# Recurrent mixer with product-key experts: low-place one-hot rows made on TensorE and ScalarE, and output sums over both channel halves in one product

## The chip, the cores and the metric

One Trainium2 chip, one program on all 8 cores. Each core takes half of one of the 4 sequences. The metric is the device time of the slowest core in microseconds (us).

## The reference, cut to what matters

Input x is (4, 2048, 256). After a layer norm the result is `x + s * silu(f)`, where s is a recurrent mixer of 16 heads of 16 channels and f a product-key expert layer.

```python
def step(S, inp):                       # the mixer, once per token
    r_, w_, k_, v_, kk_, b_ = inp
    sab = einsum('bhvk,bhk->bhv', S, kk_)
    S = S * exp(w_)[:, :, None, :] + sab[..., None] * b_[:, :, None, :] + v_[..., None] * k_[:, :, None, :]
    y = einsum('bhvk,bhk->bhv', S, r_)
...
v1, i1 = top_k(s1, 10); v2, i2 = top_k(s2, 10)            # the experts: 64 + 64 keys, 8 heads
vals, best = top_k(all 100 sums of a head, 10)
expert_idx = i1 * 64 + i2 of the best ten
h = gelu(x . w_down[expert_idx]) * softmax(vals)
out = sum of h * w_up[expert_idx]
```

## The kernel before

**Tiling.** A core runs its tokens as 8 segments side by side and 16 rounds of 16 steps; a step advances all segments by one token, so there are 256 steps. Two rounds feed one tile of 128 own tokens, 8 tiles in all. In the text below a step has its number in its tile, 0 to 31 (`jt` in the code), so a tile's steps 0 to 15 are an even round and 16 to 31 an odd one.

**The step** is a ring of four engines' instructions. VectorE (DVE) forms `t_kk` from the last state (L1651); TensorE sums it over the channels of a head into `ps_u` (the product `ps_u<-t_kk`); VectorE multiplies `ps_u` by `behind` (L1657) and adds `t_dvk` into the next state (`ring`, L1668). GpSimd (POOL) makes `t_dvk` beside it. VectorE's other work stands in three places of a step: `beside` (between L1651 and L1657), `between` (between L1657 and L1668) and `after`. The order on every engine is written out by hand: tables such as `EXPERTS_AT`, `HIGH_AT`, `DISTANCES_AT` and `Y_AT` give the steps at which a piece of other work is issued, and each engine runs its queue in that order.

**Expert rows.** For a tile, 80 picks (8 heads of 10) by 128 tokens become a weight table over 128 high places and 32 low places. Tokens go in 8 chunks of 16. Per chunk there is a one-hot row of the high place (`oh_a`) and one of the low place (`oh_e`). `oh_e` times the two halves of the softmax weight gives `oh_1` and `oh_2`; TensorE multiplies these with `oh_a` (`weights`, into the banks `ps_s`), and VectorE multiplies the gelu rows by the result (`weigh`, L1394). VectorE makes `oh_e` by comparing a row of numbers with `lo_t` (`one_hots`, L1374, in `beside`), then two multiplications (L1380 in `between`, L1383 in `after`). `EXPERTS_AT["one_hots"]` puts chunk 0 at the end of step 30, and chunks 1 to 7 at steps 5, 8, 10, 16, 18, 21 and 23.

Of the high places, chunks 3, 4 and 5 come already by another way: TensorE writes the distance between a pick's place and each place into a bank (`distances`: two products, the second taking the row of numbers off), ScalarE (ACT) takes `Abs` of it (L904) and then `Relu(1 - d)` (L908). `distance_bank` is `ps_a0` for chunks 3 and 4 and `ps_h` for chunk 5; `DISTANCES_AT` gives the twelve quarters their steps, 10 to 18. Four other chunks are made on ScalarE alone by `high_quarter` (four L882 and one L887 for a quarter).

**Output sums.** For every two quarters of a round, `readout` sums the products `zr` over the 16 rows of a head on TensorE into `ps_f`: a 128x128 matrix picked from `spread` is loaded and 96 columns (3 kinds by 32 tokens) go through, 16 rows for each of the 2 channel halves. The profile shows every such float32 call as two MATMUL records. `Y_AT` spreads the 32 calls over steps.

## Time and profile before

| what | us |
| --- | --- |
| runs: lowest, median, highest | 1232.84, 1233.74, 1234.47 |
| the profiled execution, its own time | 1235.13 |
| its span, slowest core (core 1) | 1233.4 |
| spans of all cores | 1225.8 to 1233.4 |
| busy on that core: PE, DVE, POOL, ACT | 1076.8, 1069.7, 866.9, 672.3 |
| steps of the scan, first L1651 to last L1668 | 83.5 to 1162.3 |

The span is one execution of the slowest core; the 1.7 us between it and the time lie outside the first and last instruction. Before 83 us the kernel loads its constants and projects the first round; after 1162 us comes a part that joins the segments and writes the output. The six inner tiles (after the first, before the last) take about 135 us each.

### The profile page before, as it was taken

How to read it: one execution, taken by the hardware profiler on the slowest of the kernel's cores; microseconds unless marked ns; L12 is line 12 of the kernel's file. 1: busy time of each engine (PE TensorE's matmuls, PEld its weight loads, DVE VectorE, ACT ScalarE, POOL GpSimd, SP SyncE). 2: the span in 40 equal slices, each digit the busy share in tenths (PEclk: the TensorE clock that was granted, in tenths of full speed). 3: DMA queues.
4: the chain of work that ended last, by engine and by line, in shares of the span. 5: the costliest groups of instructions: out<-in, count | busy, mean ns of one | idle time of the engine just before them, and what ended most of it. 6: DMA issues, size and time to landing. Idle time of an engine off the chain costs nothing.

```text
span 1233.4 us, 24470 instructions; the slowest of 8 cores (1225.8 to 1233.4 us)
## 1 busy us (share of the span) xinstructions
PE 1076.8 (87%) x8294; PEld 880.9 (71%) x8294; DVE 1069.7 (87%) x3548; ACT 672.3 (55%) x1624; POOL 866.9 (70%) x1160
## 2 busy tenths in 40 slices
...
GB/s 296 106 46 1 35 21 46 25 34 29 14 44 15 41 21 46 25 42 20 33 37 15 47 3 51 19 42 20 42 25 33 29 14 44 3 51 16 133 141 34
DMA packets 80989, 53.64 MB, mean 43 GB/s; under 512 B 51808, under 2 KB 77536, under 8 KB 80224
## 3 DMA queue, kind: packets, MB, share of 16 engines
...
## 4 chain that ended last, share of the span: by engine, by line
PE 43%; DVE 37%; issue 7%; POOL 6%; ACT 5%; DMA 1%; DVEq 0%; SPq 0%; POOLq 0%; ACTq 0%
PE ps_f L1691 13%; PE ps_a L1691 10%; PE ps_h L1691 9%; PE ps_u L1691 8%; DVE ring L1668 5%; DVE t_kk L1651 4%; DVE ps_u L1657 3%; PE ps_s L1691 2%; DVE scores L1296 2%; DVE pairs L1282 2%; POOL t_dvk L775 2%; POOL zr L750 2%; DVE oh L1380 2%; DVE scores L1301 1%; DVE sel L1305 1%
## 5 line engine op out<-in xcount | busy, mean ns | idle before, releaser
L775 POOL TENSOR_TENSOR t_dvk<-ring,decay 128x384 f32<-128x384 f32 x256 | 231.9, 906 | 172.1 <-DVE ring L1668 172.1
L1691 PE MATMUL ps_u<-t_kk,cst 128*128 128x384 f32 x512 | 230.6, 533 | 62.0 <-DVE t_kk L1651 61.4
L1691 PEld LDWEIGHTS ps_f<-zr,cst 128*128 128x128 f32 x2048 | 242.8, 192 | 16.5 <-issue 2.1
L1691 PE MATMUL ps_f<-zr,cst 128*128 128x96 f32 x2048 | 246.2, 276 | 1.2 <-DVE zr L1425 1.2
L1657 DVE TENSOR_TENSOR ps_u<-ps_u,behind 128x384 f32<-128x384 f32 x256 | 142.3, 556 | 74.9 <-PE ps_u L1691 74.3
L750 POOL TENSOR_TENSOR zr<-ring,r_t 128x256 f32<-128x256 f32 x252 | 198.8, 803 | 0.0
L781 POOL TENSOR_TENSOR t_dvk<-t_dvk,vk 128x128 f32<-128x128 f32 x256 | 160.6, 627 | 24.8 <-POOL t_dvk L775 0.9
L882 ACT ACTIVATE oh_a<-iota_e,neg_hi 80x128 f16<-80x128 f16 x512 | 162.0, 388 | 0.0
L1691 PEld LDWEIGHTS ps_u<-t_kk,cst 128*128 128x128 f32 x512 | 84.4, 195 | 98.0 <-DVE t_kk L1651 87.6
L1691 PEld LDWEIGHTS ps_h<-xh,wdown 128*128 128x128 f32 x1024 | 132.5, 205 | 14.9 <-ACT gh L1024 3.0
L1651 DVE TENSOR_TENSOR t_kk<-ring,ps_k 128x384 f32<-128x384 f32 x256 | 139.7, 546 | 3.8
L1668 DVE TENSOR_TENSOR ring<-ps_u,t_dvk 128x384 f32<-128x384 f32 x256 | 139.5, 545 | 3.8 <-POOL t_dvk L781 1.1
L1691 PE MATMUL ps_h<-wup,gh 128*128 128x256 f32 x512 | 134.9, 414 | 6.1 <-DVE gh L1394 6.1
L1691 PE MATMUL ps_h<-xh,wdown 128*128 128x128 f32 x1024 | 136.6, 290 | 0.8 <-ACT gh L1024 0.7
L1691 PEld LDWEIGHTS ps_h<-wup,gh 128*128 128x128 f32 x512 | 105.5, 210 | 32.5 <-DVE gh L1394 11.3
L743 POOL TENSOR_TENSOR zr<-ring,k_fin 128x64 f32<-128x64 f32 (+1 forms) x192 | 116.6, 622 | 0.0
L729 POOL TENSOR_TENSOR vk<-vk,k_fin 128x256 f32<-128x256 f32 x128 | 93.3, 743 | 1.1 <-DVE k_fin L1197 1.1
L1691 PE MATMUL ps_a<-xf,cst 128*128 128x64 f32 (+2 forms) x576 | 73.7, 285 | 10.6 <-DVE xf L1158 9.0
L1691 PEld LDWEIGHTS ps_a<-xf,cst 128*128 128x128 f32 (+1 forms) x576 | 69.9, 196 | 18.3 <-DVE xf L1158 14.6
L887 ACT ACTIVATE oh_a<-oh_a 80x512 f16<-80x512 f16 x128 | 80.6, 630 | 4.0
L1691 PEld LDWEIGHTS ps_s<-oh,oh_a 80*128 80x128 f16 x2048 | 65.8, 96 | 18.8 <-issue 9.9
L959 ACT ACTIVATE xf<-ps_a,cst 128x128 f32<-128x128 f32 x32 | 11.8, 368 | 108.4 <-PE ps_a L1691 108.4
...
## 6 DMA issues: line engine op xcount, KB each, us to landing
vk<-v_scratch SPq DMA_DIRECT2D x128, 128.0 KB
...
```

Source lines behind the costliest of these rows:

```text
L729: gp.tensor_tensor(o, o, v(k_fin[n % 2], m * TOK + q * QT + SS, (0, N), (1, SS)), ALU.mult).then_inc(s_vk, 1)
L743: i = gp.tensor_tensor(v(zr, base + 2 * ZK + i0, (STEPS, FIRST), (OT, N), (1, count)), states(STEPS * q + i0 - 1, m * HW + 2 * OWN * N, FI ...
L750: i = gp.tensor_tensor(v(zr, base + (kind - 1) * ZK, (STEPS, OWN), (OT, N), (1, STEPS)), states(STEPS * q, m * HW + (kind - 1) * OWN * N, ...
L775: gp.tensor_tensor(v(t_dvk, 0, *STATE), state_after(j - 1), of_step(decay[turn.par], j), ALU.mult).then_inc(s_pd, 1)
L781: gp.tensor_tensor(o, o, v(vk, j // STEPS * VQ + j % STEPS, (N * SS, HALVES), (STEPS, OWN), (SS, N)), ALU.add).then_inc(s_dvk, 1)
L882: i = sc.activation(v(oh_a[k % HIGH_BUFFERS], m * P, (1, P), n=SEL), v(iota_e16, 0, (2, P), n=SEL), ACT.Abs, bias=v(neg_hi, k * CH + m, (1 ...
L887: sc.activation(o, o, ACT.Relu, bias=1.0, scale=-1.0).then_inc(s_high, 1)
L1282: i = ve.tensor_tensor(v(dst, at, (NCAND, FH), (nj, ni), (1, nj)), v(src, i0, (32, FH), (1, ni), (0, nj)), v(src, 16, (32, FH), (0, ni), ( ...
L1651: ve.tensor_tensor(v(t_kk, 0, *STATE), state_after(j - 1), of_step(before, j), ALU.mult).then_inc(s_tkk, 1)
L1657: ve.tensor_tensor(v(ps_u, 0, *STATE), v(ps_u, 0, *STATE), of_step(behind[par], j), ALU.mult).then_inc(s_ub, 1)
L1668: ve.tensor_tensor(state_after(j), v(ps_u, 0, *STATE), v(t_dvk, 0, *STATE), ALU.add).then_inc(s_state, 1)
L1691: return te.matmul(o, lhs, rhs, start=first, stop=last)
```

## The change

- The compare on VectorE (L1374) goes. `low_distances` on TensorE writes the distances of a chunk's low places (two 512-column float16 products, as `distances` does), and `low_one_hots` on ScalarE takes `Abs` and then `Relu(1 - d)` into `oh_e`, which now has two buffers. `LOW_AT` gives chunks 0 to 7 the steps 28 (of the tile before), 0, 3, 9, 11, 13, 18 and 19, at the end of the step on TensorE.
- Banks: `ps_s[1]` for chunks 0 to 2, `ps_a0` for 3 to 5, `ps_h` for 6 and 7. Where a bank also takes far distances, each product waits until ScalarE has taken the one before.
- The low place is no longer transposed (`picks` makes two transposes, not three), nor copied by ScalarE (L1000); VectorE casts it to float16 (`lof16`) where it cast it to float32.
- VectorE's chunk 3 goes from step 10 to step 12.
- `readout` takes both channel halves in one call of 192 columns: 16 calls for two quarters in place of 32. The first waits for both halves' products. The counts in `Y_AT` are halved.

```diff
-DVE_LINKS = (2, 2, 4, 117, 8)
+DVE_LINKS = (2, 2, 4, 117)
-EXPERTS_AT = {"one_hots": (-1, 5, 8, 10, 16, 18, 21, 23), ...
+EXPERTS_AT = {"one_hots": (-1, 5, 8, 12, 16, 18, 21, 23), ...
+LOW_AT = (-4, 0, 3, 9, 11, 13, 18, 19)
-Y_AT = ({14: (0, 12), 15: (0, 8), 16: (0, 4), 18: (0, 8), 19: (1, 6), 21: (1, 12), 23: (1, 14)},
-        {16: (0, 10), 17: (0, 8), 18: (0, 6), 19: (0, 8), 21: (1, 14), 23: (1, 18)},
-        {12: (0, 10), 13: (0, 11), 14: (0, 11), 17: (1, 32)})
+Y_AT = ({14: (0, 6), 15: (0, 4), 16: (0, 2), 18: (0, 4), 19: (1, 3), 21: (1, 6), 23: (1, 7)},
+        {16: (0, 5), 17: (0, 4), 18: (0, 3), 19: (0, 4), 21: (1, 7), 23: (1, 9)},
+        {12: (0, 5), 13: (0, 5), 14: (0, 6), 17: (1, 16)})
...
+        def low_bank(k):
+            return ps_s[1] if k < 3 else ps_a0 if k < 6 else ps_h
...
+            def low_one_hots(u, k):
+                rows = v(oh_e[k % 2], 0, (2 * ER, CH // 2), (1, 2), (2, ER), n=SEL)
+                need(act, s_oh, NCH * u + k - 1)
+                act.wait_ge(s_low_dist, NCH * u + k + 1)
+                sc.activation(rows, v(low_bank(k), 0, (2 * ER, CH // 2), (ER, 2), (1, ER), n=SEL),
+                              ACT.Abs).then_inc(s_low_taken, 1)
+                act.wait_ge(s_low_taken, NCH * u + k + 1)
+                sc.activation(oh_e[k % 2][:, :], oh_e[k % 2][:, :], ACT.Relu, bias=1.0, scale=-1.0).then_inc(s_low, 1)
...
-                cc.inc(ve.tensor_tensor(all_places(oh_e, ER), places(ER), over_places(lo_t, k, ER), ALU.is_equal))
...
-            def times_first_part(k):
-                cc.wait()
+            def times_first_part(n, k):
+                dve.wait_ge(s_low, NCH * n + k + 1)
...
+            def low_distances(u, k):
+                if k == 0:
+                    pe.wait_ge(s_sel, u + 1)
+                    need(pe, s_g, NCH * u)
+                if k == 3:
+                    pe.wait_ge(s_c3, 2 * u + 2)
+                if k >= 4:
+                    need(pe, s_taken, len(DISTANCES_AT) * u + sum(at < (LOW_AT[k], 1) for at in DISTANCES_AT))
+                if k == 6:
+                    pe.wait_ge(s_gelu, 8 * u + 8)
+                need(pe, s_low_taken, NCH * u + k)
+                o = v(low_bank(k), 0, (1, 512), n=SEL)
+                mm(o, lof16[:, :], v(ident16, k * CH, (1, CH), (0, ER)), True, False)
+                mm(o, less_one16[:, :], v(iota_e16, 0, (0, CH), (2, ER)), False, True).then_inc(s_low_dist, 1)
...
             def distances(u, quarter):
...
                 need(pe, s_taken, len(DISTANCES_AT) * u + quarter)
+                need(pe, s_low_taken, NCH * u + sum(at < DISTANCES_AT[quarter][0] + DISTANCES_AT[quarter][1] for at in LOW_AT))
...
+                for row in rows:
+                    i = mm(v(ps_f, pair * 2 * SS, (OT, HALVES * KINDS), (1, 2 * SS)), c_("spread", N - 1 - row, (1, P)),
+                           v(zr, row * OT + pair * 2 * SS, (ZK, HALVES * KINDS), (1, 2 * SS)), row == 0, row == N - 1)
```

The places on which the prediction rests, as the built programs order them. On VectorE, steps 10 to 12 of a tile (L1651/L1671 forms `t_kk`, L1657/L1677 multiplies `ps_u`, L1668/L1688 writes the state; line numbers are each program's own). Before:

```order
L1651 TENSOR_TENSOR t_kk<-ring,ps_k 128x384
L1374 TENSOR_TENSOR oh_e<-iota_e,lo_t 80x512
L1657 TENSOR_TENSOR ps_u<-ps_u,behind 128x384
L1380 TENSOR_TENSOR oh<-oh_e,w_t 80x512
L1668 TENSOR_TENSOR ring<-ps_u,t_dvk 128x384
L1383 TENSOR_TENSOR oh<-oh_e,w_t 80x512
L1651 TENSOR_TENSOR t_kk<-ring,ps_k 128x384
L1176 TENSOR_TENSOR xf<-xf 128x256
```

And in the changed program:

```order
L1671 TENSOR_TENSOR t_kk<-ring,ps_k 128x384
L1677 TENSOR_TENSOR ps_u<-ps_u,behind 128x384
L1688 TENSOR_TENSOR ring<-ps_u,t_dvk 128x384
L1671 TENSOR_TENSOR t_kk<-ring,ps_k 128x384
L1199 TENSOR_TENSOR xf<-xf 128x256
```

Step 10 keeps nothing but the ring's three instructions; the two multiplications of chunk 3 now stand in step 12, around its L1688.

On TensorE, from step 13's product `ps_u<-t_kk` to step 14's (`ident,hif` and `iota_e,less_one` are the two products of a far distance, `ident,lof` the first of a low one; `xh,wdown` are the down products). Before:

```order
L1691 MATMUL ps_u<-t_kk,cst 128x384
L1691 MATMUL ps_a<-low_k,cst 128x128 x2
L1691 MATMUL ps_h<-xh,wdown 128x128 x8
L1691 MATMUL ps_a<-ident,hif 80x512
L1691 MATMUL ps_a<-iota_e,less_one 80x512
L1691 MATMUL ps_u<-t_kk,cst 128x384
```

And in the changed program:

```order
L1711 MATMUL ps_u<-t_kk,cst 128x384
L1711 MATMUL ps_a<-low_k,cst 128x128 x2
L1711 MATMUL ps_h<-xh,wdown 128x128 x8
L1711 MATMUL ps_a<-ident,lof 80x512
L1711 MATMUL ps_a<-iota_e,less_one 80x512
L1711 MATMUL ps_a<-ident,hif 80x512
L1711 MATMUL ps_a<-iota_e,less_one 80x512
L1711 MATMUL ps_u<-t_kk,cst 128x384
```

Two more products stand ahead of the step's own, and the far pair behind them writes the bank that the low pair has just written. Steps 11 to 12 have the same turn, with the step product between the two pairs.

On ScalarE, steps 12 and 13 of a tile (L1024/L1045 is the gelu, L904/L926 takes a far distance, L984/L1006 copies the norms). Before:

```order
L1024 ACTIVATE gh<-ps_h 128x512
L904 ACTIVATE oh_a<-ps_a 80x512
L984 COPY low_k<-ps_a 16x128
L1024 ACTIVATE gh<-ps_h 128x512
L904 ACTIVATE oh_a<-ps_a 80x512
L908 ACTIVATE oh_a<-oh_a 80x2048
```

And in the changed program:

```order
L1045 ACTIVATE gh<-ps_h 128x512
L926 ACTIVATE oh_a<-ps_a 80x512
L1006 COPY low_k<-ps_a 16x128
L1045 ACTIVATE gh<-ps_h 128x512
L911 ACTIVATE oh_e<-ps_a 80x8x2x32
L914 ACTIVATE oh_e<-oh_e 80x512
L926 ACTIVATE oh_a<-ps_a 80x512
L930 ACTIVATE oh_a<-oh_a 80x2048
```

The low chunk's two activations stand behind the gelu and ahead of the far distance.

## Rows read from the trace of the kernel before

**Rows 1.** The page, part 4: the chain that ended last, by engine

```profile
PE 43%; DVE 37%; issue 7%; POOL 6%; ACT 5%; DMA 1%; DVEq 0%; SPq 0%; POOLq 0%; ACTq 0%
```

**Rows 2.** Stretches: length, busy PE, PEld, DVE, ACT, POOL, PEclk, DMA share, GB/s

```profile
362.30:497.50 135.20, 126.12 (x1021) 104.43 (x1020) 128.51 (x435) 82.30 (x202) 109.51 (x146) 0.97 0.12 30
...
1041.00:1162.00 121.00, 114.42 (x955) 95.55 (x955) 79.10 (x155) 55.72 (x124) 97.11 (x139) 0.99 0.19 54
```

**Rows 3.** Groups by line and form: line, count, busy us, mean ns, idle before

```profile
L887 ACT ACTIVATE oh_a<-oh_a 80x512 f16<-80x512 f16 x128 | 80.6, 630 | 4.0
L1374 DVE TENSOR_TENSOR oh_e<-iota_e,lo_t 80x512 f16<-80x512 f16 x64 | 44.4, 693 | 0.3
L904 ACT ACTIVATE oh_a<-ps_a 80x512 f16<-80x512 f32 x64 | 37.7, 590 | 47.7 <-PE ps_a L1691 47.7
```

**Rows 4.** Timeline of DVE, steps 8, 10, 18: start us, us, instruction, idle before

```profile
534.77 0.55 DVE L1651 TENSOR_TENSOR t_kk<-ring,ps_k 128x384 f32<-128x384 f32 x1
...
536.69 0.57 DVE L1657 TENSOR_TENSOR ps_u<-ps_u,behind 128x384 f32<-128x384 f32 x1 [0.71 <-PE ps_u L1691]
...
543.88 0.55 DVE L1651 TENSOR_TENSOR t_kk<-ring,ps_k 128x384 f32<-128x384 f32 x1
...
545.44 0.57 DVE L1657 TENSOR_TENSOR ps_u<-ps_u,behind 128x384 f32<-128x384 f32 x1 [0.37 <-PE ps_u L1691]
...
576.26 0.55 DVE L1651 TENSOR_TENSOR t_kk<-ring,ps_k 128x384 f32<-128x384 f32 x1
...
577.98 0.55 DVE L1657 TENSOR_TENSOR ps_u<-ps_u,behind 128x384 f32<-128x384 f32 x1
```

**Rows 5.** Timeline of PE: readout at step 7, up products at 31, distances at 10

```profile
531.82 4.15 PE L1691 MATMUL ps_f<-zr,cst 128*128 128x96 f32 x36
...
631.11 3.19 PE L1691 MATMUL ps_h<-wup,gh 128*128 128x256 f32 x14
...
547.39 0.39 PE L1691 MATMUL ps_a<-ident,hif 128*80 128x512 f16 x1
...
547.84 0.90 PE L1691 MATMUL ps_u<-t_kk,cst 128*128 128x384 f32 x2
```

**Rows 6.** Timeline of DVE, steps 23 and 30, and of ACT, step 29

```profile
597.45 0.59 DVE L1374 TENSOR_TENSOR oh_e<-iota_e,lo_t 80x512 f16<-80x512 f16 x1
...
627.85 0.80 DVE L1374 TENSOR_TENSOR oh_e<-iota_e,lo_t 80x512 f16<-80x512 f16 x1
628.57 0.55 DVE L1657 TENSOR_TENSOR ps_u<-ps_u,behind 128x384 f32<-128x384 f32 x1
...
623.17 0.24 ACT L984 COPY low_k<-ps_a 16x128 f32<-16x128 f32 x1
```

**Rows 7.** Timeline of PE at step 18, of DVE at steps 19 and 21

```profile
578.42 1.92 PE L1691 MATMUL ps_f<-zr,cst 128*128 128x96 f32 x16
...
581.82 0.48 DVE L1148 SCALAR_TENSOR_TENSOR xf<-ps_a,cst,xx 128x64 f32<-128x64 f32 x2 [1.50 <-PE ps_a L1691]
...
590.64 0.57 DVE L1657 TENSOR_TENSOR ps_u<-ps_u,behind 128x384 f32<-128x384 f32 x1 [1.21 <-PE ps_u L1691]
```

**Rows 8.** Timeline of PE at steps 12 and 14, of DVE at step 14

```profile
552.48 0.91 PE L1691 MATMUL ps_u<-t_kk,cst 128*128 128x384 f32 x2 [1.95 <-DVE t_kk L1651]
...
560.67 0.91 PE L1691 MATMUL ps_u<-t_kk,cst 128*128 128x384 f32 x2 [0.41 <-DVE t_kk L1651]
...
562.38 0.55 DVE L1657 TENSOR_TENSOR ps_u<-ps_u,behind 128x384 f32<-128x384 f32 x1
```

**Rows 9.** A stretch (columns of rows 2) at steps 25 and 26; PE, DVE there

```profile
606.10:612.90 6.80, 6.10 (x14) 4.21 (x13) 5.99 (x9) 1.68 (x7) 6.64 (x9) 0.50 0.46 107
...
607.43 4.64 PE L1691 MATMUL ps_h<-wup,gh 128*128 128x256 f32 x10 [0.70 <-DVE gh L1394]
...
613.24 0.57 DVE L1657 TENSOR_TENSOR ps_u<-ps_u,behind 128x384 f32<-128x384 f32 x1 [1.11 <-PE ps_u L1691]
```

**Rows 10.** Timeline of PE behind the last step: the last readout

```profile
1163.54 7.36 PE L1691 MATMUL ps_f<-zr,cst 128*128 128x96 f32 x64 [1.17 <-DVE zr L1425]
```

More of the change, by code:

```diff
@@ L311, in build @@
         hi_t = sb("hi_t", P, F16, SEL)
-        lo_t = sb("lo_t", P, F16, SEL)
         w1_t = sb("w1_t", P, F16, SEL)
@@ L316, in build @@
         oh_a = [sb(f"oh_a{i}", CH * P, F16, SEL) for i in range(HIGH_BUFFERS)]
-        oh_e = sb("oh_e", CH * ER, F16, SEL)
+        oh_e = [sb(f"oh_e{i}", CH * ER, F16, SEL) for i in range(2)]
         oh_1 = [sb(f"oh_1{i}", CH * ER, F16, SEL) for i in range(2)]
@@ L435, in build @@
         s_near = sem("s_near")
+        s_low_dist = sem("s_low_dist")
+        s_low_taken = sem("s_low_taken")
+        s_low = sem("s_low")
         s_s = sem("s_s")
@@ L485, in build @@
         s_db = sem("s_db")
-        s_dc = sem("s_dc")
         s_act = sem("s_act")
@@ L547, in distances_at, with low_at @@
             return [q for q, at in enumerate(DISTANCES_AT) if turn.experts and at == (jt, place)]
+        def low_at(turn, jt):
+            return [(u, k) for u, gone in ((turn.t - 1, 0), (turn.t, 1)) if u in range(tiles)
+                    for k, at in enumerate(LOW_AT) if at == jt - JT * gone]
+        def low_bank(k):
+            return ps_s[1] if k < 3 else ps_a0 if k < 6 else ps_h
         def distance_bank(k):
@@ L999, in _ @@
                             sc.activation(neg_hi[:, :], v(ps_s[0], 0, (1, P), n=SEL), ACT.Copy, scale=-1.0)
-                            sc.copy(lo_t[:, :], v(ps_s[0], P, (1, P), n=SEL))
                             sc.activation(w1_t[:, :], v(ps_s[0], 2 * P, (1, P), n=SEL), ACT.Copy,
@@ L1024, in _ @@
                             sc.activation(v(gh, q * 512, (1, 512)), ps_h[:, :], ACT.Gelu).then_inc(s_gelu, 1)
+                        for u, k in low_at(turn, jt):
+                            low_one_hots(u, k)
                         for u, q in high_at(turn, jt):
@@ L1093, in _ @@
             dve.wait_ge(s_pre, 2)
-            cs, ct, ca, cb, cc = (Chain(dve, s, n) for s, n in zip((s_ds, s_dt, s_da, s_db, s_dc), DVE_LINKS))
+            cs, ct, ca, cb = (Chain(dve, s, n) for s, n in zip((s_ds, s_dt, s_da, s_db), DVE_LINKS))
             def mean_and_variance(chain, stage, rows, count, st, mv, ve_, done):
@@ L1321, in pick_last_parts @@
                 cb.wait()
-                ve.tensor_copy(lof[:, :], sel_lo[:, :])
                 ve.tensor_copy(hif[:, :], sel_hi[:, :])
                 need(dve, s_dist, len(DISTANCES_AT) * n)
+                need(dve, s_low_dist, NCH * n)
+                ve.tensor_copy(lof16[:, :], sel_lo[:, :])
                 ve.tensor_copy(hif16[:, :], sel_hi[:, :])
@@ L1367, in one_hots @@
                 if k == 0:
-                    cc.start(n)
                     second_part(n)
@@ L1607, in between @@
                         pick_second_parts()
-                for _, k in one_hots_at(turn, jt):
-                    times_first_part(k)
+                for u, k in one_hots_at(turn, jt):
+                    times_first_part(u, k)
             def after(turn, j, jt, once):
@@ L1832, in picks @@
                 need(pe, s_g, NCH * u)
-                for m, src in enumerate((hif, lof, wsel)):
+                for m, src in ((0, hif), (2, wsel)):
                     i = te.transpose(v(ps_s[0], m * P, (1, P), n=SEL), src[:, :], ident)
                 i.then_inc(s_selp, 1)
+            def low_distances(u, k):
[12 more added lines that the diff above has]
+                mm(o, less_one16[:, :], v(iota_e16, 0, (0, CH), (2, ER)), False, True).then_inc(s_low_dist, 1)
             def distances(u, quarter):
@@ L1875, in weights @@
                     pe.wait_ge(s_near, len(FAR_CHUNKS) * u + FAR_CHUNKS.index(k) + 1)
+                if k == 1:
+                    pe.wait_ge(s_low_taken, NCH * u + 3)
                 if by_act:
```

34 lines of the change are left out of this document (17 added, 17 removed).

## The prediction, made before the result was known

> **What bounds the kernel now.** I read the chain by engine first: TensorE 43% and VectorE 37%, in turn [rows 1]. Then the stretches: in an inner tile of 135.2 us VectorE is busy for 128.5, TensorE for 126.1, ScalarE for 82.3 [rows 2]. So VectorE is hardly ever idle, TensorE little more, and only ScalarE has room. The last tile is another case: no picks are left, VectorE is busy for 79 of 121 us, TensorE for 114 [rows 2], and TensorE sets the pace.
>
> A busy engine says what may be gained, not what is. For that I read single steps. A step has a floor: at step 10 only the compare stands between `t_kk` and the product with `behind`, VectorE still waits 0.37 us, and from the start of the one to the start of the other are 545.44 - 543.88 = 1.56 us [rows 4]. That is the way through TensorE and back. What VectorE does in `beside` within these 1.56 us costs nothing, and to take it out gains nothing. The compare that the change removes stands in just this place.
>
> **What goes on VectorE.** 64 compares of 0.69 us [rows 3], 8 for each tile. For each I ask how far its step is above the floor:
> - Steps 23 and 30 are long. There the compare counts in full: about 0.5 (its 0.59 us, less the overlap with the next) and 628.57 - 627.85 = 0.72 [rows 6].
> - Step 8: 536.69 - 534.77 = 1.92, so 0.36 above the floor [rows 4]. It waits 0.71 us for TensorE, which comes out of 36 readout records at step 7; those become 18 (below) and end 1.1 us sooner, so the 0.36 can be had.
> - Step 18: 577.98 - 576.26 = 1.72, so 0.16 [rows 4]. Steps 5 and 16 I take between steps 18 and 8, at 0.25 each.
> - Step 21 waits 1.21 us for TensorE after the compare [rows 7]: nothing.
> - Step 10 is at the floor. It loses its two multiplications to step 12, which pays for them: zero.
>
> Sum: 0.5 + 0.72 + 0.36 + 0.16 + 0.5 = 2.24 us a tile, of 5.5 removed. VectorE's new wait for ScalarE's row (`s_low`) is for one that was asked for three steps earlier or more, so it is free.
>
> **What goes on TensorE.** 36 records of 96 columns take 4.15 us and 14 of 256 columns 3.19 us, of which the last one's way out is no spacing: some 0.112 and 0.213 us a record [rows 5]. A record of 192 columns was never run. It lies between 0.112 (as now, if the matrix load sets the pace) and 0.224 (twice); I take 0.75 of the 256-column one, 0.16, since these are paced by their columns. Two calls (four records, 0.448) become one (two records, 0.32): 0.064 us less for each old call. The Trainium skill (TensorE: Matmul & The Clock Gate, LDWEIGHTS) gives a load of 128 columns as about 107 ns, and the rows of 96 columns agree. With its spacing of N / 2.4 + 2.5 ns (Back-to-back issue gap) a 192-column record would fit under that load, at about the 0.112 of now. The 256-column rows, at 0.213 for a float32 record, speak against it; what it would give stands among the rivals.
>
> Where it counts: at step 19 VectorE waits 1.50 us for a product that stands right behind 16 readout records of step 18 [rows 7]. They become 8: 16 x 0.112 - 8 x 0.16 = 0.5 us a tile. The saving at step 7 is already used above. In the other steps VectorE's own work nearly always ends last (128.5 of 135.2 us [rows 2]): zero, as long as VectorE stays the later one.
>
> **What is added.** TensorE gets two products for each chunk; a like pair takes 547.84 - 547.39 = 0.45 us [rows 5]. ScalarE gets an `Abs` of 0.59 and a `Relu` of 0.63 [rows 3], about 9 us a tile against 53 idle, less a copy of `lo_t`. The Trainium skill (ScalarE: Activation LUTs, Rules for kernel authors) tells authors to put functions such as relu on VectorE, as the faster one. Here 1.22 us replace 0.69, so the rule holds for the engine's time; if ScalarE were what is waited for, the change would cost 64 x 0.53 = 34 us.
>
> But order matters more than sums. Four pieces are queued behind new waits:
> - Step 28: the pair delays step 29's product, and ScalarE's 1.2 us come ahead of its copy L984 [rows 6], for which the norms' product on TensorE waits, and behind that the scores and step 30's product. I charge 0.1 at step 29 and 0.3 of the 0.72 at step 30.
> - Step 11: TensorE is idle for 1.95 us before step 12's product [rows 8]; pair and `Abs` fit into that, except that the far pair behind the product waits for ScalarE, which is then in a gelu. Absorbed.
> - Step 13: low pair, then the far pair waits until ScalarE has read the bank, then step 14's product: 0.45 + 0.59 + 0.39 (a product's own length, as the way out) = 1.43 us. Cover: TensorE's 0.41 idle and VectorE's 562.38 - 561.58 = 0.80 [rows 8], together 1.21. With what step 12 passes on I charge 0.4 (ends: 0 and 1.4).
> - Steps 18 and 19: ScalarE falls back by two chunks, 2.4 us, before it must copy the next round's projections at step 21. I charge zero, out of its 53 idle us a tile. Steps 0, 3 and 9: zero too, since the pair's 0.45 us stands against readouts that get shorter by 0.5 or more, and at step 9 VectorE is the later one.
>
> SyncE's and GpSimd's orders do not change.
>
> **The sum.** Inner tile: -2.24 - 0.5 + 0.1 + 0.3 + 0.4 = -1.94; six of them -11.6. First tile, which has no readouts in its first half: half of that, -1. Last tile: 160 old readout calls x 0.064 = -10.2, seven pairs x 0.45 = +3.2, and two turns of the bank like step 13's with no cover, 2 to 4: -3 to -5, I take -4. The last readout, 64 records in 7.36 us [rows 10], becomes 32 x 0.16 = 5.1, but waits for both halves' products instead of one: -1. Together -17.6 from the profiled execution's 1235.1, so 1217.5; that execution was 1.4 above the median, so about **1216 us**.
>
> **The rivals.**
> - *The whole compare counts* (0.14): if the time that VectorE frees comes back in the steps around, 64 x 0.6 (the mean of the 0.5 and the 0.72 above) = 39 us go, to about 1195. For it: VectorE's 128.5 of 135.2. Against it: the waits of 0.37, 0.71 and 1.21 us at three of the eight places.
> - *TensorE's clock falls more often* (0.13). Between 606.1 and 612.9 us the granted clock is 0.50, the 1.2 GHz level; TensorE stood idle for 0.70 us there, waiting for VectorE, and at the end VectorE waits 1.11 us for it [rows 9]. Lighter readouts leave TensorE idle more often. Two more such stretches a tile, 2.2 us, take the gain back: 1230 to 1234.
> - *Slower: TensorE and ScalarE take turns on the shared bank, and the steps wait* (0.12). The place is low chunks 4 to 7 against the far distances on `ps_a0` and `ps_h`. If all four turns are exposed at 1.43 us, that is 5.7 a tile against 2.74 gained: +3 x 7 = +21, some 1254. It decides as soon as two of the four turns are exposed in full. The skill's advice on relu would then come true, through ScalarE's queue.
> - *The wide product saves nothing* (0.07): at 0.224 us a record, step 19's 0.5 and step 8's 0.36 go (6.5 x 0.86 = 5.6), and so do the last tile's 10.2 and the last readout's 1: some 1232 is left.
> - *The wide product costs no more than the narrow one* (0.06), as the load rule above has it: 0.048 us less for a record. That is 0.38 at step 19, 7.7 in the last tile and 1.5 at the end, 12 in all: some 1204.
>
> **How the numbers follow.** My forecast has 0.48, with 1206 to 1224 from its own unknowns. The range, 1200 to 1238, adds the clock case and both wide-product cases, half of the first rival, and leaves out the rest. A measurement of this kernel tells about 0.2% (2.5 us) from no change. Faster: 0.48 + 0.14 + 0.06, half of the clock case and most of the 0.07, some 0.80. Same: 0.08, the rest of these. Slower: 0.12.
>
> **What would show it.** Right: no compare on VectorE; step 23 about 0.5 and step 8 about 0.35 us shorter, steps 10 and 21 longer in their wait for TensorE by what was removed; readout records spaced 0.16 us; step 19's wait of 1.50 down to 1.0; inner tiles at 133 us. Wrong: waits of VectorE for TensorE at steps 13 to 15 over 1 us or at steps 29 to 31 at all beyond 0.3 (third rival), granted clock in inner tiles under 0.95 (second), inner tiles under 131 us (first), record spacing of 0.22 or 0.11 (the last two).

## The result

The changed kernel takes 1218.43 us (median of 4 runs, 1217.44 to 1223.58) against 1233.29 for the kernel before beside it: a ratio of 0.9888, interval 0.9871 to 0.9905. The forecast was 1216. The profiled execution took 1218.48 us, its span is 1216.7 on core 3.

The page, part 4, of the changed kernel (before: [rows 1]):

```profile
DVE 35%; PE 35%; ACT 10%; POOL 10%; issue 7%; DMA 3%; DVEq 0%; SPq 0%; ACTq 0%; POOLq 0%
```

TensorE's share of the chain fell from 43% to 35%, ScalarE's rose from 5 to 10, GpSimd's from 6 to 10. Stretches of the changed kernel, with the columns of [rows 2]: two inner tiles and the last one.

```profile
355.25:489.58 134.33, 122.83 (x908) 97.41 (x907) 124.16 (x427) 92.23 (x216) 109.59 (x146) 0.97 0.12 30
...
622.31:755.04 132.73, 120.67 (x908) 94.58 (x907) 124.03 (x427) 92.23 (x216) 109.40 (x146) 1.00 0.12 31
...
1021.36:1143.24 121.88, 109.70 (x809) 87.88 (x809) 75.64 (x149) 65.28 (x140) 97.95 (x139) 0.97 0.19 54
```

Most inner tiles now take 132.73 us, with a full clock. The last tile has not gained: 121.88 against 121.5 before. VectorE lost 4.5 us of work a tile, but the tile only 2.5 in the mean over the cores (135.4 to 132.9). Waits of PE and of DVE in the changed kernel (total us, times, longest):

```profile
PE ps_a L1711 <- ACT oh_e L911: 15.8, 16, 2.3
```

```profile
DVE ps_u L1677 <- PE ps_u L1711: 95.4, 84, 3.7
```

VectorE waits for TensorE 21 us longer than before (74.3, 69 times): much of what left its queue came back as waiting. Timeline of DVE in the tile that starts at 622.31, steps 8, 9, 10, 19 and 30:

```profile
657.08 0.55 DVE L1671 TENSOR_TENSOR t_kk<-ring,ps_k 128x384 f32<-128x384 f32 x1
658.73 0.57 DVE L1677 TENSOR_TENSOR ps_u<-ps_u,behind 128x384 f32<-128x384 f32 x1 [1.10 <-PE ps_u L1711]
...
660.93 1.72 DVE L1305 TENSOR_TENSOR pairs<-topv 128x80 f32<-128x80 f32 x5
662.57 2.39 DVE L1305 TENSOR_TENSOR pairs<-scores 128x80 f32<-128x80 f32 x5
...
667.63 0.57 DVE L1677 TENSOR_TENSOR ps_u<-ps_u,behind 128x384 f32<-128x384 f32 x1 [1.01 <-PE ps_u L1711]
...
703.89 0.47 DVE L1171 SCALAR_TENSOR_TENSOR xf<-ps_a,cst,xx 128x64 f32<-128x64 f32 x2 [1.06 <-PE ps_a L1711]
...
748.96 0.57 DVE L1677 TENSOR_TENSOR ps_u<-ps_u,behind 128x384 f32<-128x384 f32 x1 [0.50 <-PE ps_u L1711]
```

Step 10 stands at the floor (667.63 - 666.07 = 1.56) and now waits 1.01; step 19's wait fell from 1.50 [rows 7] to 1.06. Timeline of PE: readout at step 7, the far pairs behind a low one in steps 12 and 14 of that tile and in steps 13 and 14 of the last one, and the last readout:

```profile
654.11 3.09 PE L1711 MATMUL ps_f<-zr,cst 128*128 128x192 f32 x18
...
675.97 0.38 PE L1711 MATMUL ps_a<-ident,hif 128*80 128x512 f16 x1 [0.82 <-ACT oh_e L911]
...
683.82 0.38 PE L1711 MATMUL ps_a<-ident,hif 128*80 128x512 f16 x1 [0.97 <-ACT oh_e L911]
...
1071.82 0.38 PE L1711 MATMUL ps_a<-ident,hif 128*80 128x512 f16 x1 [2.27 <-ACT oh_e L911]
...
1079.69 0.38 PE L1711 MATMUL ps_a<-ident,hif 128*80 128x512 f16 x1 [0.99 <-ACT oh_e L911]
...
1145.52 7.12 PE L1711 MATMUL ps_f<-zr,cst 128*128 128x192 f32 x32 [2.17 <-DVE zr L1445]
```

A record of 192 columns starts every 0.162 us (18 in 3.09, with the last one's way out). The last readout here ran partly at half clock; on six cores, core 0 among them, it ran at full clock and took 5.44.

### The profile page after: what moved, and what is told of

It is laid out like the page before. It is cut to its first block, busy times and chain, and to the rows that moved or that the text cites. A ratio compares the mean times of both kernels' runs of the same rounds, so it can differ in the third digit from the quotient of the medians.

```text
span 1216.7 us, 22946 instructions; the slowest of 8 cores (1209.6 to 1216.7 us)
## 1 busy us (share of the span) xinstructions
PE 1035.2 (85%) x7390; PEld 812.2 (67%) x7390; DVE 1035.4 (85%) x3484; ACT 751.8 (62%) x1744; POOL 867.6 (71%) x1160
## 4 chain that ended last, share of the span: by engine, by line
DVE 35%; PE 35%; ACT 10%; POOL 10%; issue 7%; DMA 3%; DVEq 0%; SPq 0%; ACTq 0%; POOLq 0%
PE ps_h L1711 11%; PE ps_a L1711 9%; PE ps_u L1711 7%; PE ps_f L1711 5%; DVE t_kk L1671 4%; DVE ring L1688 4%; DVE ps_u L1677 3%; POOL t_dvk L792 3%; POOL t_dvk L786 3%; POOL zr L761 2%; PE ps_s L1711 2%; DVE pairs L1305 2%; DVE topi L1276 2%; DVE scores L1264 2%; DVE scores L1319 2%
## 5 line engine op out<-in xcount | busy, mean ns | idle before, releaser
L1711 PE MATMUL ps_u<-t_kk,cst 128*128 128x384 f32 x512 | 225.8, 523 | 58.4 <-DVE t_kk L1671 58.1
L1677 DVE TENSOR_TENSOR ps_u<-ps_u,behind 128x384 f32<-128x384 f32 x256 | 142.6, 557 | 95.8 <-PE ps_u L1711 95.4
L761 POOL TENSOR_TENSOR zr<-ring,r_t 128x256 f32<-128x256 f32 x252 | 193.7, 783 | 0.0
L1711 PE MATMUL ps_f<-zr,cst 128*128 128x192 f32 x1024 | 187.4, 331 | 2.2 <-DVE zr L1445 2.2
L792 POOL TENSOR_TENSOR t_dvk<-t_dvk,vk 128x128 f32<-128x128 f32 x256 | 165.2, 645 | 24.8 <-POOL t_dvk L786 0.9
L1711 PEld LDWEIGHTS ps_f<-zr,cst 128*128 128x128 f32 x1024 | 170.5, 191 | 17.2 <-issue 2.5
L1671 DVE TENSOR_TENSOR t_kk<-ring,ps_k 128x384 f32<-128x384 f32 x256 | 139.8, 546 | 4.0
L1688 DVE TENSOR_TENSOR ring<-ps_u,t_dvk 128x384 f32<-128x384 f32 x256 | 139.5, 545 | 3.3 <-issue 0.5
L1711 PEld LDWEIGHTS ps_h<-xh,wdown 128*128 128x128 f32 x1024 | 128.4, 199 | 16.3 <-ACT gh L1045 4.9
L1711 PE MATMUL ps_h<-xh,wdown 128*128 128x128 f32 x1024 | 132.7, 285 | 0.9 <-ACT gh L1045 0.4
L1711 PE MATMUL ps_h<-wup,gh 128*128 128x256 f32 x512 | 127.3, 397 | 6.7 <-DVE gh L1414 6.7
L1711 PEld LDWEIGHTS ps_h<-wup,gh 128*128 128x128 f32 x512 | 100.6, 200 | 29.8 <-DVE gh L1414 11.3
L740 POOL TENSOR_TENSOR vk<-vk,k_fin 128x256 f32<-128x256 f32 x128 | 94.0, 749 | 1.1 <-DVE k_fin L1220 1.1
L1711 PE MATMUL ps_s<-oh,oh_a 80*128 80x32 f16 (+1 forms) x2048 | 66.4, 184 | 0.9 <-issue 0.5
```

What stands on the lines that cost most here:

```text
L740: gp.tensor_tensor(o, o, v(k_fin[n % 2], m * TOK + q * QT + SS, (0, N), (1, SS)), ALU.mult).then_inc(s_vk, 1)
L761: i = gp.tensor_tensor(v(zr, base + (kind - 1) * ZK, (STEPS, OWN), (OT, N), (1, STEPS)), states(STEPS * q, m * HW + (kind - 1) * OWN * N, ...
L792: gp.tensor_tensor(o, o, v(vk, j // STEPS * VQ + j % STEPS, (N * SS, HALVES), (STEPS, OWN), (SS, N)), ALU.add).then_inc(s_dvk, 1)
L1671: ve.tensor_tensor(v(t_kk, 0, *STATE), state_after(j - 1), of_step(before, j), ALU.mult).then_inc(s_tkk, 1)
L1677: ve.tensor_tensor(v(ps_u, 0, *STATE), v(ps_u, 0, *STATE), of_step(behind[par], j), ALU.mult).then_inc(s_ub, 1)
L1688: ve.tensor_tensor(state_after(j), v(ps_u, 0, *STATE), v(t_dvk, 0, *STATE), ALU.add).then_inc(s_state, 1)
```

## How the runs are read

Two tables, worked out from the traces, serve all runs. The first gives the time from one `t_kk` to the next, for inner tiles in which TensorE's clock was full at that step (us); "tile" is their sum over all 32 steps. Such a tile, without a half-clock stretch that costs time, is called undisturbed below.

```
step                5    8    9    10   11   12   13   16   18   19   21   23   30   31    tile
before             3.69 4.08 5.03 3.36 4.63 3.82 4.36 3.50 3.50 4.92 4.21 4.65 4.51 4.80  134.1
changed            3.43 3.40 5.60 2.75 4.80 4.62 4.70 3.26 3.40 4.47 4.21 4.06 4.26 4.89  132.7
readout alone      3.69 3.40 5.60 3.36 4.63 3.82 4.36 3.21 3.51 4.09 4.21 4.66 4.51 4.80  132.6
compare left out   3.44 4.08 5.02 3.37 4.63 3.82 4.36 3.60 3.41 4.93 4.21 4.06 3.80 4.66  132.7
both of these      3.44 3.40 5.59 3.37 4.63 3.82 4.36 3.25 3.37 4.24 4.20 4.06 3.81 4.66  130.9
```

Before, no inner tile was without a costly half-clock stretch. The 134.1 is the tile of 135.18 us less what its stretch cost at steps 13, 15 and 16 (0.73 + 0.06 + 0.30). The tile of 134.95, whose stretch lies at steps 26 and 27 instead (1.20 - 0.35), gives the same.

The second has means over the 8 cores of the profiled execution (first tile, one inner tile, last tile, whole scan), the timed ratio to the kernel before, and how many of the 48 inner tiles (6 on each core) had a stretch that cost time: one that begins at step 12, and a long one (over 6 us) at steps 24 to 26 without such a one ahead of it. Four executions of the changed kernel differed by 3.5 us in the mean span of their cores (1211.4 to 1214.9), so a difference of 3 us in the scan decides nothing by itself; the single steps, which repeat to 0.02 us, do.

```
                     first inner  last    scan   ratio [interval]         step 12, long 25
before               143.4 135.4 121.4  1077.4                            33, 15
changed              140.9 132.9 121.6  1060.1   0.9888 [0.9871, 0.9905]    8, 3
e1_readout_alone     141.6 133.6 116.5  1059.8   0.9898 [0.9883, 0.9913]   20, 14
e2_low_alone         143.8 136.1 127.1  1087.5   1.0096 [1.0081, 1.0111]   24, 1
e3_no_compare        140.6 133.1 121.1  1060.6   0.9875 [0.9860, 0.9890]   10, 1
e4_no_compare_wide   138.2 132.0 115.4  1045.2   0.9778 [0.9754, 0.9803]   30, 0
e5_chunk3_at_10      140.3 133.0 120.2  1058.2   0.9848 [0.9807, 0.9889]    5, 9
e6_fewer_turns       143.1 134.3 121.3  1070.4   0.9950 [0.9922, 0.9978]   15, 16
e7_vk_earlier        141.4 132.9 120.7  1059.2   0.9891 [0.9850, 0.9932]    0, 8
e8_last_by_compare   141.5 133.2 116.8  1057.4   0.9852 [0.9795, 0.9910]    8, 4
e9_short_abs         139.5 132.2 119.3  1052.3   0.9845 [0.9796, 0.9894]    0, 24
e10_combined         141.3 133.3 116.2  1057.3   0.9853 [0.9833, 0.9872]   29, 3
e11_combined_low0    137.8 133.3 116.0  1053.3   0.9842 [0.9817, 0.9866]   16, 1
e12_filled           140.3 133.0 117.4  1055.9   0.9872 [0.9850, 0.9895]    0, 30
```

## The experiments

### The change in its two halves

**Wide readout alone** on the kernel before.

```diff
-Y_AT = ({14: (0, 12), 15: (0, 8), ...
+Y_AT = ({14: (0, 6), 15: (0, 4), ...
...
-                for i_ in rows:
+                for row in rows:
...
```

> The kernel before with the wide readout alone (192 columns, halved counts); compares stay on VectorE. Theory (only what lies above the 1.56 us floor counts, readout at 0.16 us a record): step 19 about 0.45 us shorter in each inner tile, step 8 about 0.35 shorter (there the readout ended last, not the compare), step 9 perhaps longer by as much as in the changed kernel (0.57), last tile about 10 us shorter since nothing is added on TensorE, last readout 1 us: about -14 us, ratio 0.988 to 0.990. Rival 'the compare carries the gain': only steps 8 and 19 and little in the last tile, -4 us, ratio 0.997. Rival 'TensorE's clock carries it': the half-clock stretches at steps 12 to 13 and 25 to 26 become fewer here already, and step 26 is 0.7 us shorter.

Scan 17.6 us shorter: as much as the whole change gives. Step 8 lost 0.68 and step 19 0.83, step 9 got 0.57 longer, as in the changed kernel. The last tile gained 4.9, not 10. "The compare carries the gain" falls.

**Low rows alone**: the changed kernel with the old readout.

> The changed kernel with the old readout of 96 columns: only the low one-hot rows are changed. Theory: steps 5, 16, 18, 23 and 30 are shorter as in the changed kernel (0.2, 0.4, 0.1, 0.6, 0.3), steps 8 and 19 are not, so inner tiles -1.5 us each, but the last tile, paced by TensorE, gets 8 to 10 us longer by the seven pairs and their turns with ScalarE: in all 0 us, ratio 0.996 to 1.004. Rival 'the compare carries the gain': -12 us or more, ratio 0.990 or less. Rival 'clock': fewer half-clock stretches here, and step 26 shorter, if TensorE's added products are the cause.

Slower, by 10.1 us of scan; 0 was expected. The last tile got 5.7 longer, and the inner tiles 0.7 longer instead of 1.5 shorter: with the old records still in its queue, TensorE comes late where it did not before (VectorE waits for it 0.49 at step 4 and 0.33 at step 6). An undisturbed tile takes 135.3, 1.2 more than before; only the half-clock stretches cost less here.

**Compare left out**, nothing added; then with the wide readout as well.

```diff
-                cc.inc(ve.tensor_tensor(all_places(oh_e, ER), ...
+                if n == 0 and k == 0:
+                    ve.tensor_tensor(all_places(oh_e, ER), ...).then_inc(s_dc, 1)
...
```

> The kernel before with the compare left out: the low one-hot row is made once, for the first chunk of the first tile, and the same row is used for all others, so the expert part of the output is not the reference's. No work is added on TensorE or ScalarE. Theory (floor of 1.56 us): steps 5, 16, 18, 23, 30 shorter by 0.2, 0.4, 0.1, 0.6, 0.7, steps 8, 10 and 21 wait instead, so -2 us for each inner tile, -1 for the first, 0 to -1 for the last: about -13 us, ratio 0.988 to 0.992. Rival 'the whole compare counts': 64 x 0.6 = -38 us, ratio 0.969.

> The kernel before with the compare left out (as in the run before, so the expert part of the output is not the reference's) and the wide readout: the changed kernel without its work on TensorE and ScalarE for the low rows, and with chunk 3 at step 10. Theory: the gains of the two add, about -27 us, ratio 0.977 to 0.980, and what lies between this run and the changed kernel, some 12 us, is the price of the added pairs, nearly all of it in the last tile (10 us). Rival 'the added work is hidden': no more than 3 us between the two.

Scan -16.8 and -32.1: the gains nearly add (17.6 + 16.8 = 34.4). In the table the floor stands out: steps 8, 10 and 21 gain nothing from the compare's going, steps 23 and 30 gain 0.59 and 0.71, step 5 0.25. Undisturbed, a tile gains 1.4, not 5.5. And the changed kernel is 14.8 us of scan behind the last run: that is the price of making the rows another way, with chunk 3's move among it (5.9 in six inner tiles, 6.2 in the last, 2.7 in the first). Nearly all of the price was expected in the last tile. It eats all that the compare's removal adds to the wide readout (32.1 - 17.6 = 14.5).

### What the added work costs

**Chunk 3 back at step 10.**

```diff
-EXPERTS_AT = {"one_hots": (-1, 5, 8, 12, 16, ...
+EXPERTS_AT = {"one_hots": (-1, 5, 8, 10, 16, ...
```

> The changed kernel with VectorE's chunk 3 back at step 10. Theory: the move to step 12 was not neutral. Against the kernel before, step 10 lost 0.61 us, steps 11 and 12 gained 0.17 and 0.80, so 0.36 a tile; undone, inner tiles are 0.36 shorter and the run some 2.5 us shorter than the changed kernel, ratio 0.985 to 0.988. Rival 'the move was needed': the row of chunk 3, asked for at the end of step 9, is not ready in step 10, VectorE waits for ScalarE there, by 0.5 us or more, and the run is 1 to 4 us longer than the changed kernel.

Steps 10 to 13 took 3.37 + 4.64 + 3.82 + 4.36 = 16.19 in place of 2.75 + 4.81 + 4.62 + 4.71 = 16.89: the move had cost 0.70. But steps 14 and 16 took 0.56 and 0.14 more: at step 14 VectorE now waits 0.47 us for TensorE, which has the turn of the bank ahead of it. Inner tiles 133.0, as in the changed kernel; the scan's 1.9 us less lie in the first and the last tile. The price of the move over steps 10 to 13 was twice what was thought, but the move spares as much at steps 14 and 16, so nothing is to be had by undoing it alone. The rival's wait at step 10 did not show.

**Other places for low chunks 4 and 5**, so that none stands between two far pairs.

```diff
-DISTANCES_AT = ((10, 1), ...
+DISTANCES_AT = ((11, 1), ...
-LOW_AT = (-4, 0, 3, 9, 11, 13, 18, 19)
+LOW_AT = (-4, 0, 3, 9, 10, 15, 18, 19)
...
-            return ps_s[1] if k < 3 else ps_a0 if k < 6 else ps_h
+            return ps_s[1] if k < 3 else ps_a0 if k < 5 else ps_h
...
```

> The changed kernel with low chunk 4 at step 10 and low chunk 5 at step 15 on the other bank, and the first far quarter at step 11: no low pair stands between two far pairs of its bank any more. Theory (in the last tile the turns of TensorE and ScalarE on the shared bank cost time, in inner tiles they hide): steps 12 to 14 of the last tile, 14.25 us in the changed kernel and 11.23 before, come down by 1.5 to 2.5; inner tiles -0.3 at most in the mean, where a half-clock stretch falls on steps 12 to 13; in all -2 to -4 us against the changed kernel. Rival 'it is the pairs' own time on TensorE, not the turns': steps 12 to 14 fall by no more than what moves to steps 10, 11 and 15, sum within 0.5 us.

10 us of scan longer. A far pair took the low pair's place in step 12 and waited 1.41 us for ScalarE, not 0.82, as ScalarE's two passes over the low pair now came ahead of its gelu there. Step 18 took 0.71 more, and an undisturbed tile 133.5 in place of 132.7. Step 13 ran at half clock in 15 of the 48 tiles (5.5 to 7.2 us) against 8, and the long stretch at steps 25 and 26 came in 16 against 3. The turns had been moved, not removed. The last tile changed by 0.3.

**ScalarE's two passes cut to two columns.**

```diff
+                    i = sc.activation(v(oh_e[k % 2], 0, (1, 2), n=SEL), v(low_bank(k), 0, (1, 2), n=SEL), ACT.Abs)
...
```

> The changed kernel with ScalarE's part of the low rows cut to two columns for every chunk after the first two of the first tile, so those rows are not made and the expert part of the output is not the reference's. TensorE's pairs, their banks and their places are as in the changed kernel. It parts the price of the added work (14.8 us between the changed kernel and the one without compare and without pairs, mean over the cores) into TensorE's own time and the wait for ScalarE. Theory 'turns': steps 11 to 14 of the last tile lose 1.5 to 3 us and step 30 of inner tiles 0.3 or more, in all -4 to -8 us against the changed kernel. Theory 'the pairs' own time': last tile within 1 us of 121.6, step 30 as it was, in all within 2 us.

Scan -7.8, the turns' theory: about half of the 14.8 us is the wait for ScalarE, in the shared banks and in its own queue together. Step 30 fell by 0.46 and the last tile by 2.3; steps 11 to 14 there by 1.1 at full clock, less than expected. An undisturbed inner tile took 131.7 to 131.8, between the 130.9 without the pairs and 132.7; most of what is left is the 0.70 of chunk 3's move.

**The last tile by compare.** Tiles 0 to 6 as in the changed kernel, tile 7 as in the one before.

```diff
+                if n == tiles - 1:
+                    ve.tensor_tensor(all_places(oh_e[k % 2], ER), places(ER), over_places(lo_t, k, ER),
+                                     ALU.is_equal).then_inc(s_dc, 1)
...
```

> The changed kernel with the compare on VectorE for the last tile alone; tiles 0 to 6 keep the rows from distances. Theory (the added pairs pay in the last tile, where VectorE has room and TensorE has none): last tile from 121.9 to the 118.2 of the wide readout alone, so -3 to -4 us against the changed kernel, ratio 0.984 to 0.987. Rival 'the last tile's cost is the clock, which fell there in both': within 1 us of the changed kernel.

Last tile 116.8, 4.7 shorter, where 3.7 was expected. The clock fell there all the same, on five of the eight cores over steps 24 to 26 (117.3 to 118.2), so it was the added pairs.

### GpSimd beside VectorE

In the kernel before, step 9's ten sums of pairs took 1.75 and 1.79 us (timeline of DVE):

```profile
674.25 1.75 DVE L1282 TENSOR_TENSOR pairs<-topv 128x80 f32<-128x80 f32 x5
675.93 1.79 DVE L1282 TENSOR_TENSOR pairs<-scores 128x80 f32<-128x80 f32 x5
```

In the changed one the second five take 2.39. Step 8 is 0.68 shorter, so step 9 begins with more of GpSimd's queue still to come.

```diff
-            VK_AT = {3: ((1, 0), (1, 1)), 4: ((2, 0), (2, 1)), 8: ((3, 0),), 9: ((3, 1),), ...
+            VK_AT = {3: ((1, 0), (1, 1)), 4: ((2, 0), (2, 1)), 7: ((3, 0),), 8: ((3, 1),), ...
```

> The changed kernel with GpSimd's products on vk for the last quarter at steps 7 and 8 of a round in place of 8 and 9. Theory (step 9's extra 0.57 us is VectorE's ten small sums of pairs slowed by GpSimd's work beside them, since the shorter step 8 leaves GpSimd that much later): step 9 falls by 0.3 to 0.6 us, steps 7 and 8 change by less than 0.2, inner tiles -0.3 to -0.6, some -3 us against the changed kernel. Rival 'step 9 is paced by VectorE alone or by something else': step 9 stays at 5.6. Second rival: what is moved falls on other small work of VectorE's at steps 7 and 23 and costs there what step 9 gains.

Timeline of DVE in that run, steps 9 and 23, and of POOL at step 23:

```profile
665.39 1.81 DVE L1305 TENSOR_TENSOR pairs<-scores 128x80 f32<-128x80 f32 x5
...
723.64 0.89 DVE L1402 TENSOR_TENSOR oh<-oh_e,w_t 80x512 f16<-80x512 f16 x1
724.45 0.54 DVE L1688 TENSOR_TENSOR ring<-ps_u,t_dvk 128x384 f32<-128x384 f32 x1
724.92 0.41 DVE L1405 TENSOR_TENSOR oh<-oh_e,w_t 80x512 f16<-80x512 f16 x1
```

```profile
723.52 0.73 POOL L740 TENSOR_TENSOR vk<-vk,k_fin 128x256 f32<-128x256 f32 x1
```

Step 9 is back at 5.02, so GpSimd was the cause. But in odd rounds the moved product lies beside step 23's multiplication, which takes 0.89 instead of the 0.41 of its twin, which begins with GpSimd idle; steps 23 and 31 got 0.48 and 0.46 longer. The first theory and the second rival both held, and the sum is nought. The Trainium skill (SBUF — State Buffer, Who interferes with whom) says that a VectorE instruction with two inputs in SBUF contends with a GpSimd instruction that reads SBUF. The 0.89 of L1402 beside L740 agrees: both have two such inputs.

### Versions that put the gains together, and the clock

**Last tile by compare, and the earlier products in even rounds only.**

```diff
+            VK_EARLIER = {**VK_AT, 7: ((3, 0),), 8: ((3, 1),), 9: ()}
...
-                        for q, m in VK_AT.get(j, ()):
+                        for q, m in (VK_AT if r % 2 else VK_EARLIER).get(j, ()):
```

> The changed kernel with the compare on VectorE for the last tile alone, and GpSimd's products on vk for the last quarter one step earlier in even rounds only (steps 7 and 8; odd rounds stay, since steps 23 and 31 got 0.48 longer there). Theory (both gains stand on their own and add): last tile 117 us, step 9 of every tile but the last at 5.0 instead of 5.6 and steps 23 and 31 as in the changed kernel, so -4.5 and -3.5 to -4: -8 us against the changed kernel, ratio 0.981 to 0.983. Rival 'GpSimd's work always finds another step to slow': inner tiles as in the changed kernel, only the last tile's gain, ratio 0.985.

0.9853, not 0.981. Step 9 took 5.02 and steps 23 and 31 stayed, so an undisturbed inner tile came to 132.16, as expected; but the mean rose to 133.3, as 29 tiles in place of 8 had a half-clock stretch from step 12 on. Two neighbouring tiles of this run, steps 12 to 14 (stretches, columns of [rows 2]):

```profile
412.79:426.35 13.56, 11.11 (x63) 7.91 (x64) 13.42 (x64) 9.23 (x14) 11.40 (x16) 1.00 0.03 10
544.94:559.98 15.04, 12.42 (x62) 9.41 (x63) 13.59 (x64) 9.09 (x14) 11.61 (x16) 0.89 0.03 11
```

The second lost 1.5 us to TensorE's clock: granted 0.89 in the mean, 0.50 (1.2 GHz) for a part of it. Yet at step 12 TensorE did and waited the same in both (timeline of PE, step 12 of each):

```profile
413.40 0.91 PE L1727 MATMUL ps_u<-t_kk,cst 128*128 128x384 f32 x2 [1.19 <-DVE t_kk L1687]
415.13 0.38 PE L1727 MATMUL ps_a<-ident,hif 128*80 128x512 f16 x1 [0.82 <-ACT oh_e L917]
...
545.55 0.91 PE L1727 MATMUL ps_u<-t_kk,cst 128*128 128x384 f32 x2 [1.18 <-DVE t_kk L1687]
547.28 0.38 PE L1727 MATMUL ps_a<-ident,hif 128*80 128x512 f16 x1 [0.82 <-ACT oh_e L917]
```

**The idle time of steps 11 and 12 filled** with products that nothing reads, in the combined kernel.

```diff
+            def fill(count):
+                need(pe, s_yr, turn.r)
+                for _ in range(count):
+                    mm(v(ps_f, 0, (1, 512), n=SEL), less_one16[:, :], v(iota_e16, 0, (0, CH), (2, ER)))
...
+                    if t in range(1, tiles) and turn.experts and turn.jt + j == 12:
+                        fill(2)
...
+                    if t in range(1, tiles) and turn.experts and turn.jt + j == 11:
+                        fill(4)
```

> The kernel of the combined run with six more products on TensorE in each inner tile, whose sums nothing reads: four at the end of step 11 and two behind step 12's product, 0.22 us each, in the 1.18 and 0.82 us that TensorE stands idle there. The output is the reference's. In the combined run inner tiles whose steps 12 to 13 fell to half clock took 133.8 us and the others 132.2, at the same idle times to 0.02 us. Theory (the fall comes from TensorE standing idle there): no stretch at half clock begins at steps 11 to 13 of an inner tile, step 13 is 4.7 and step 14 4.24 in all of them, inner tiles 132.2, some 6 us less than the combined run. Rival 'the falls are not TensorE's own idle time but something that comes over it, as often as before': the same share of tiles falls, time as the combined run. Third: the products are in the way (step 12 waits longer for ScalarE's bank, or the product of step 12 comes later) and the run is longer.

Stretches of that run, steps 12 to 14 and 25 to 26 of one tile, and PE's timeline around step 12:

```profile
537.90:551.47 13.57, 11.84 (x67) 8.15 (x66) 13.43 (x64) 9.23 (x14) 11.40 (x16) 1.00 0.03 10
590.75:600.72 9.97, 8.85 (x25) 6.25 (x25) 8.77 (x14) 3.23 (x10) 9.01 (x11) 0.66 0.42 99
```

```profile
537.16 1.03 PE L1727 MATMUL ps_f<-iota_e,less_one 128*80 128x512 f16 x4
538.51 0.91 PE L1727 MATMUL ps_u<-t_kk,cst 128*128 128x384 f32 x2 [0.33 <-DVE t_kk L1687]
539.26 0.60 PE L1727 MATMUL ps_f<-iota_e,less_one 128*80 128x512 f16 x2
540.25 0.38 PE L1727 MATMUL ps_a<-ident,hif 128*80 128x512 f16 x1 [0.39 <-ACT oh_e L917]
```

No stretch began at step 12 in any of the 48 tiles, against 29, as the theory had it. That does not show the cause. In the run with the earlier products in all rounds none began there either, and TensorE stood idle as long in both places (its timeline of PE, step 12):

```profile
543.41 0.91 PE L1711 MATMUL ps_u<-t_kk,cst 128*128 128x384 f32 x2 [1.17 <-DVE t_kk L1671]
545.16 0.38 PE L1711 MATMUL ps_a<-ident,hif 128*80 128x512 f16 x1 [0.84 <-ACT oh_e L911]
```

Without the filling these two waits are the same in every inner tile of six runs (1.17 to 1.20 and 0.80 to 0.84 us). Yet the stretch came in 0 of the 48 tiles with the earlier products, 8 in the changed kernel and with the last tile by compare, 16 in the run below, 24 with the low rows alone and 29 in the combined run. So what decides stays open, and a run without one can't be put down to the filling. A gain is not there at all: in 30 tiles, against 3, the stretch at steps 25 and 26 became a long one, step 26 took 4.94 in place of 4.38 in the mean over the 48 tiles, and the time is that of the combined run.

**Low chunk 0 at step 30** instead of 28, in the combined kernel.

```diff
-LOW_AT = (-4, 0, 3, 9, 11, 13, 18, 19)
+LOW_AT = (-2, 0, 3, 9, 11, 13, 18, 19)
```

> The run before with the low pair of chunk 0 at the end of step 30 in place of step 28. Theory (at step 30 VectorE waits 0.50 us because the pair and ScalarE's 1.2 us stand ahead of the norms' copy; without the compare alone the step took 3.81): step 30 from 4.27 to about 3.8, step 31 no longer than it was, since the row is used only late in it; inner tiles -0.4, in all -3 us against the run before. Rival: pair and ScalarE's work now stand ahead of step 31's product and of what ScalarE has to do there, and step 31 or 0 gets longer by as much.

Timeline of DVE at step 1:

```profile
626.14 0.42 DVE L1434 SCALAR_TENSOR_TENSOR sg_f<-sg_f,ps_h 128x256 f32<-128x256 f32 x1 [1.54 <-ACT sg_f L852]
```

Step 30 fell to 3.82 and step 31 to 4.66, as the theory had it, and step 1 rose from 4.57 to 5.64, as the rival had it, one step later than named: ScalarE comes late to its next copy. Its 0.9842 [0.9817, 0.9866] is the lowest ratio with the reference's output: the interval ends just below that of the changed kernel, but holds the combined run's value. Of the scan's 4.0 us less than the combined run, 3.8 are lost ahead of it, as the scan begins that much later.

## Why the prediction came out, step by step

The total was right to 2.4 us, in part by luck. In the mean over the cores the forecast's -11.6 for six inner tiles came out as -15.0, and its -4 for the last tile as +0.2. Of the -15.0 only 8.4 are work and waits; 6.6 are half-clock stretches that became fewer, which the forecast had at nothing and a rival as a loss.

- **The 1.56 us floor** held: steps 10 and 21 gained nothing (their waits grew by 0.64 and 0.74 us; step 10 then got shorter by the two multiplications that left it), step 23 gained 0.59 (said 0.5), step 5 0.26 (0.25), step 18 0.10 (0.16).
- **Step 8** was put among the compare's gains. With the compare left out alone it gains nothing; the readout alone gives all of its 0.68, and step 9 takes 0.57 back through GpSimd. The forecast had GpSimd at nothing, as its order does not change; so 0.11 is left of the 0.36. Step 16's 0.24 is the readout's too: without the compare alone the step was no shorter.
- **The readout**: 0.16 us a record was right, and the wait at step 19 (1.06, said 1.0). The Trainium skill (TensorE: Matmul & The Clock Gate, Back-to-back issue gap) gives isolated products a spacing of N / 2.4 + 2.5 ns, by which a record of 192 columns would need an estimated 0.083 us and so hide under the matrix load, at the last rival's 0.112. For these float32 records the runs show 0.162, and that decides.
- **Chunk 3's move**, "zero", and the 0.4 charged to step 14 were the step that failed in the inner tile. The move costs 0.70 over steps 10 to 13; 0.34 of it is at step 13, where two instructions of VectorE (L1224) take 1.23 us in place of 0.84. In return step 14 pays nothing: with chunk 3 at step 10 it pays 0.56, and step 16 pays 0.14. Together the two terms came to 0.70, where 0.4 was said. Step 30 gained 0.25, not 0.42, and step 31 lost 0.09.
- So the undisturbed tile gained 134.1 - 132.7 = 1.4, not 1.94. **The clock** gave the rest: what it costs an inner tile, in the mean over the cores, fell from 135.4 - 134.1 = 1.3 to 0.2. This is the kernel's own and no chance of one execution: the mean granted clock was 0.947 to 0.951 in all four, and 0.934 to 0.937 before. Why it fell less often stays open, as the runs above show. The second rival had the sign wrong for inner tiles. It was right for the last one: on six cores the clock now fell at step 13 (6.63 in place of 5.00 at full clock), on two over steps 24 to 26, where step 26 takes 4.61 and 4.78 instead of 3.53. That costs the last tile some 1.8 us in the mean, against 0.6 before.
- **The last tile** was to gain 4 and gained nothing: without half-clock stretches it would be 119.8 against 120.8, an estimate from its steps, and the clock took that back. The pairs and their turns cost 5.1 (121.6 against the 116.5 of the readout alone), said 5.2 to 7.2. Mis-sized was the readout's term: 160 calls at 0.064 should give 10.2, and gave 4.9. "TensorE sets the pace" is not true of every step: several came down to 2.73, the step's own round, and could gain no more, and the clock took a part back (1.3 in the mean, 2.4 on the profiled core of that run, at steps 25 to 27).
- **The third rival's** mechanism is real: TensorE waits 15.8 us for ScalarE on the shared banks. In undisturbed inner tiles the 0.82 and 0.97 hide behind VectorE; in the last tile 2.27 and 0.99 do not. The sign that the prediction named for it, a wait beyond 0.3 at steps 29 to 31, showed as well: 0.50 at step 30. It did not decide, since the readout had freed TensorE; with the old readout the low rows alone are 1.0% slower.

Against the forecast's idea, then: the wide readout alone shortens the scan by 17.6 us, the whole change by 17.3. The low rows add nothing in sum: -0.7 in each of seven tiles and +5.1 in the last. In inner tiles even the -0.7 is the clock: undisturbed, they take 132.7 with the low rows and 132.6 without. The first-tile and last-readout terms (-1 and -1) came out as -2.5 and, on cores at full clock, -0.9.
